# A retention and mixture-of-experts kernel: another order of the layers of the first seven expert slots, and of the loads that feed them

### What is the reference?

```python
x = x + retention(layernorm(x), Wq, Wk, Wv, Wg, Wo, gn)      # x: 2 x 1024 x 128, 8 heads
x = x + moe(layernorm(x))
# moe: 8 experts, each token goes to one
logits = x @ centroids.T
assign = argmax(logits)
xn = layernorm(x) * ln_g[assign] + ln_b[assign]
h  = relu(xn @ W1[assign] + b1[assign])                      # 128 -> 512
y  = x + h @ W2[assign] + b2[assign]                         # 512 -> 128
```

### What was edited?

On TensorE and ScalarE the layers of slots 0 to 6 are put in another order: between the first and second layer of a slot stands a layer of another slot, and slot 5, slot 6 and late slot 0 are woven in the same way. Slot 0's turn goes ahead of chunk 7's turn, in place of one of two spare matmuls. ScalarE takes slot 0's ReLU ahead of the inputs of slots 2 and 3, and the copy of a late slot's weights is split in two. SyncE's queue loads the weights of slots 0 and 1, then the rows of slots 0 to 4, then the weights of slots 2 to 4. VectorE's end of slot 6 goes behind late slot 0's ReLU.

```diff
--- before.py
+++ after.py
@@ -341,13 +341,15 @@
                 sp.dma_start(early_w[a][:, 1, :], w2_in.rearrange("p e c d -> p (e c d)")[:, ds(e * F, F)]).then_inc(early_w_in[a], 16)
 
             sp.wait_ge(early_plan, 1)
-            for a in range(EARLY):
+            for a in range(MID):
                 load_early_weights(a)
             first = [first_row(g) for g in range(EARLY)]
             for b in range(B):
                 sp.wait_ge(pay_out[b], 16 * (NC - 2))
             for g in range(EARLY):
                 load_rows(g, first[g])
+            for a in range(MID, EARLY):
+                load_early_weights(a)
             sp.wait_ge(mid_plan, 1)
             for a in range(EARLY, AHEAD):
                 load_early_weights(a)
@@ -649,23 +651,25 @@
                 copy_logits(n - 1, bankB)
                 for j in range(4):
                     weigh_heads(n, j)
+                early_input(0, experts[0])
                 copy_x2(n, bankB)
-                early_input(0, experts[0])
+                early_input(1, experts[1])
                 copy_logits(n, bankB)
-                for a in range(1, 4):
+                early_hidden(0, experts[0])
+                for a in range(2, 4):
                     early_input(a, experts[a])
-                early_hidden(0, experts[0])
-                early_input(4, experts[4])
                 early_hidden(1, experts[1])
                 act.wait_ge(mid_plan, 1)
                 for a in range(EARLY, AHEAD):
                     experts.append(act.value_load(expert_i[0:1, a:a + 1], min_val=0, max_val=E - 1))
-                for a in range(2, EARLY):
-                    early_hidden(a, experts[a])
-                for a in range(EARLY, AHEAD):
-                    early_input(a, experts[a])
-                for a in range(EARLY, AHEAD):
-                    early_hidden(a, experts[a])
+                early_input(4, experts[4])
+                early_hidden(2, experts[2])
+                early_hidden(3, experts[3])
+                early_input(5, experts[5])
+                early_hidden(4, experts[4])
+                early_input(6, experts[6])
+                early_hidden(5, experts[5])
+                return experts[6]
 
             act.wait_ge(pool_init, 2)
             act.activation(b1_cur[:, 0, :], half_row[:, 0:FC], ACT.Silu)
@@ -691,29 +695,40 @@
             with act.Fori(2, NC - 2) as n:
                 step(n, True, True)
             step(NC - 2, True, False)
-            last_step()
+            last_expert = last_step()
 
 
             act.wait_ge(plan_done, 1)
             for w in (w1_in_sem, w2_in_sem):
                 act.wait_ge(w, 16)
 
-            def fetch_weights(k):
+            def late_expert(k):
+                return act.value_load(expert_i[0:1, AHEAD + k:AHEAD + k + 1], min_val=0, max_val=E - 1)
+
+            def fetch_first(k, e):
 
                 j = k % RING
-                e = act.value_load(expert_i[0:1, AHEAD + k:AHEAD + k + 1], min_val=0, max_val=E - 1)
                 act.activation(w1_cur[:, j % 2, :], w1[:, ds(e * F, F)], ACT.Copy)
                 act.activation(b1_cur[:, j, :], b1[:, ds(e * FC, FC)], ACT.Copy).then_inc(w1_done, 1)
-                act.activation(w2_cur[:, j, :], w2[:, :, :, :].rearrange("p e c d -> p (e c d)")[:, ds(e * F, F)],
+
+            def fetch_second(k, e):
+
+                act.activation(w2_cur[:, k % RING, :], w2[:, :, :, :].rearrange("p e c d -> p (e c d)")[:, ds(e * F, F)],
                                ACT.Copy).then_inc(w2_done, 1)
 
-            fetch_weights(0)
-            fetch_weights(1)
+            late_experts = [late_expert(k) for k in range(2)]
+            fetch_first(0, late_experts[0])
+            early_hidden(6, last_expert)
+            fetch_first(1, late_experts[1])
+            for k in range(2):
+                fetch_second(k, late_experts[k])
             for k in range(LATE - 2):
                 if k >= 2:
                     act.wait_ge(y_mm, k - 1)
                 act.wait_ge(h_mm, k + 1)
-                fetch_weights(k + 2)
+                e = late_expert(k + 2)
+                fetch_first(k + 2, e)
+                fetch_second(k + 2, e)
 
 
         @block.tensor
@@ -982,11 +997,11 @@
                 for j in range(4):
                     mm = project_out_pair(n, j)
                 mm.then_inc(wo_mm, 1)
-                spare_matmuls(2)
+                spare_matmuls(1)
+                early_turn(0)
                 pe.wait_ge(lg_done, n)
                 turn_x2(n, bankB)
-                for a in range(2):
-                    early_turn(a)
+                early_turn(1)
                 logits(n, bankB)
                 early_first(0)
                 for a in range(2, 4):
@@ -994,11 +1009,18 @@
                 early_first(1)
                 rank_tokens(n, bankA)
                 totals(bankC[:, 0:E])
+                early_second(0)
+                early_first(2)
+                early_second(1)
                 early_turn(4)
-                early_second(0)
-                for a in range(1, EARLY):
-                    early_first(a + 1) if a + 1 < EARLY else early_turn(EARLY)
-                    early_second(a)
+                early_first(3)
+                early_second(2)
+                early_first(4)
+                early_turn(5)
+                early_second(3)
+                early_first(5)
+                early_second(4)
+                early_turn(6)
 
             pe.wait_ge(filled, 1)
             spare_matmuls(10, fill[:, 0:P], fill[:, 0:P])
@@ -1068,18 +1090,18 @@
                                    start=(c == 0), stop=(c == FC - 1))
                 mm.then_inc(y_mm, 1)
 
-            early_turn(EARLY + 1)
-            for a in range(EARLY, AHEAD):
-                early_first(a)
-            for k in range(MID):
-                turn_rows(k)
-                early_second(EARLY + k)
-            for k in range(LATE):
+            early_first(6)
+            turn_rows(0)
+            early_second(5)
+            turn_rows(1)
+            first_layer(0)
+            early_second(6)
+            turn_rows(2)
+            for k in range(1, LATE):
                 first_layer(k)
                 if k + 2 < LATE:
                     turn_rows(k + 2)
-                if k >= 1:
-                    second_layer(k - 1)
+                second_layer(k - 1)
             second_layer(LATE - 1)
 
 
@@ -1518,11 +1540,13 @@
                     eng.wait_ge(e_out[k % RING], 16 * (k // RING))
                 eng.tensor_tensor(eout[:, k % RING, :], bankU[1][k % 2][:, 0:HID], resid[:, k % RING, :], ALU.add).then_inc(eo_done, 1)
 
-            for k in range(2):
-                take_rows(k, late_experts[k])
-                finish_early(EARLY + k)
+            take_rows(0, late_experts[0])
+            finish_early(5)
+            take_rows(1, late_experts[1])
             for k in range(LATE):
                 hidden(k)
+                if k == 0:
+                    finish_early(6)
                 if k + 2 < LATE:
                     take_rows(k + 2, late_expert(k + 2))
                 if 1 <= k < LATE - 1:
```

### What does the profiler show before the change?

The page is one execution under the profiler, slowest core; times in us unless marked ns, Lnnn a source line. Parts: engine busy times, 40 slices in busy tenths (PEclk is TensorE's granted clock), DMA queues, the critical chain, the costliest instruction groups (busy, mean ns, idle before and its releaser), DMA issues.

```text
span 281.5 us, 7316 instructions
## 1 busy us (share of the span) xinstructions
PE 266.9 (95%) x2381; PEld 245.6 (87%) x2381; DVE 225.0 (80%) x811; ACT 161.7 (57%) x395; POOL 169.6 (60%) x177
## 2 busy tenths in 40 slices
PE   6899999999999999999999999999999889999990
PEld 6778878999998999889989998899989779899990
DVE  4889879998888697879687967888788985599990
ACT  3860675477448734972595268536746556766730
POOL 3483527843996198439825972797156555775552
PEclk9999999999999999999999999999999999999997
DMA  6999999999990001000100010000028175454200
GB/s 182 334 383 343 386 383 387 383 386 375 416 373 18 0 2 38 2 0 0 38 0 0 0 38 0 3 20 22 0 89 288 41 215 165 108 148 118 60 18 0
DMA packets 21373, 40.58 MB, mean 144 GB/s; under 512 B 2513, under 2 KB 8660, under 8 KB 20960
## 3 DMA queue, kind: packets, MB, share of 16 engines
q1 hardware_dynamic: 19840, 37.00, 38.1%
q0 software_dynamic: 1504, 3.22, 3.3%
HBM read 18.75 MB, written 21.92 MB: 144 GB/s over the span
## 4 chain that ended last, share of the span: by engine, by line
PE 61%; DVE 13%; POOL 13%; issue 7%; ACT 1%; POOLq 1%; DMA 1%; DVEq 0%; ACTq 0%
PE bankU L856 9%; PE bankA L835 8%; POOL out L519 7%; PE bankU L851 5%; PE bankU L793 4%; PE bankA L818 3%; PE bankB L818 2%; PE bankB L865 2%; POOL yT L406 2%; PE bankC L723 2%; DVE rot_sin L1125 2%; PE bankA L723 2%; PE bankA L724 2%; PE bankC L724 2%; PE bankA L725 2%
## 5 line engine op out<-in xcount | busy, mean ns | idle before, releaser
L406 POOL TENSOR_TENSOR yT<-yT,sg 128x512 f32<-128x512 f32 x27 | 34.6, 1302 | 46.2 <-ACT yT L576 37.8
L557 ACT ACTIVATE z<-bankU,small 128x128 f32<-128x128 f32 x124 | 45.5, 487 | 24.5 <-POOL small L395 24.5
L390 POOL TENSOR_TENSOR small<-small,half_row 128x8 f32<-128x8 f32 (+2 forms) x28 | 39.1, 1397 | 24.4 <-DVE small L1134 9.3
L576 ACT ACTIVATE yT<-bankU,gn 128x256 f32<-128x256 f32 x64 | 30.0, 574 | 13.7 <-PE bankU L793 13.7
L856 PE MATMUL bankU<-v_sb,prob 128*128 128x128 f32 x256 | 32.6, 281 | 0.0
L1131 DVE BATCH_NORM_STATS2 st_u<-bankU 128x6 f32<-128x128 f32 x128 | 26.9, 283 | 7.1 <-PE bankU L856 6.9
L856 PEld LDWEIGHTS bankU<-v_sb,prob 128*128 128x128 f32 x256 | 29.9, 192 | 1.8
L835 PE MATMUL bankA<-wo,yT 128*128 128x128 f32 x224 | 26.2, 275 | 0.0
L835 PEld LDWEIGHTS bankA<-wo,yT 128*128 128x128 f32 x224 | 25.6, 192 | 0.0
L569 ACT ACTIVATE sg<-bankD 128x512 f32<-128x512 f32 (+1 forms) x8 | 4.8, 598 | 33.1 <-PE bankD L725 33.1
L400 POOL TENSOR_TENSOR rot_q<-rot_q,rot_sin 128x512 f32<-128x512 f32 x16 | 21.0, 1310 | 4.4 <-DVE rot_sin L1125 4.4
(11 more groups left out here) (271 smaller groups left out, 770.2 us busy)
## 6 DMA issues: line engine op xcount, KB each, us to landing
bucket<-fill SPq DMA_DIRECT2D x8, 2112.0 KB, 20.5
w<-in_w SPq DMA_DIRECT2D x2, 2048.0 KB, 17.6
cst<-in_w SPq DMA_DIRECT2D x14, 256.0 KB, 3.4
w_raw<-bucket SPq DMA_DIRECT2D x23, 132.0 KB, 2.3
cst<-in_constants SPq DMA_DIRECT2D x1, 2304.0 KB, 12.7
w_raw<-in_wqkvg SPq DMA_DIRECT2D x6, 256.0 KB, 4.7
bucket<-fill SPq DMA_DIRECT2D x1, 924.0 KB, 18.2
cst<-in_constants SPq DMA_DIRECT2D x2, 384.0 KB, 5.4
```

What stands on the lines that cost most here:

```text
L390: return pool.tensor_tensor(out_ap, in_ap, half_row[:, 0:in_ap.shape[1]], ALU.pow)
L406: pool.tensor_tensor(y, y, sg[:, ds(n % 2, 1), 2 * j:2 * j + 2, :].rearrange("p a h n -> p (a h n)"), ALU.mult).then_inc(y_done, 1)
L557: a = act.activation(z[:, b, h * V:(h + 1) * V], bankU[b][h % 2][:, (h // 2) * V:(h // 2 + 1) * V], ACT.Identity, scale=rs_u[:, b, h:h + 1 ...
L576: a = act.activation(yT[:, h, :], bankU[j // 2][j % 2][:, (h % 2) * 256:(h % 2) * 256 + 256], ACT.Identity, scale=gn[:, 0, h:h + 1], bias= ...
```

### How fast was the old version?

| | before |
|---|---|
| median of 3 runs | 283.47 us (283.41 to 283.74) |
| profiled execution | 283.33 us, span 281.5 us |
| TensorE matmul busy (PE) | 266.9 us, 95% |
| VectorE busy (DVE) | 225.0 us, 80% |
| ScalarE busy (ACT) | 161.7 us, 57% |
| GpSimd busy (POOL) | 169.6 us, 60% |
| granted TensorE clock | 0.994 |

### Faster or slower?

The kernel now needs 1.5% more time.

The changed kernel takes 287.89 us in the median of four executions (286.30, 287.76, 288.02, 288.45), against 283.44 us for the kernel before beside it: 1.0147 times as long, 95% interval 1.0106 to 1.0188. The forecast was 284.1 us, 283.0 to 285.2. The profiled execution is the slowest of the four, 288.45 us with a span of 286.7 us, so its trace shows the loss at its largest. The mean clocks of the four are, in the same order, 0.994, 0.986, 0.992 and 0.986.

What follows compares the result with a forecast made beforehand. TensorE bounds from the last chunk's output projection on; slot 5's rows landing near 238.4 us plus layers, turns and waits put late slot 2 at 248.1 against 247.33, 0.7 us later: 284.1 us, range 283.0 to 285.2.

Steps and rivals of the forecast that it cites:

- the sum: From slot 5's turn at 238.4 us: nine layers 8.0, five turns 0.55, idle 0.75, ReLU waits 0.3, giving 248.1 us.
- the early rows had not been held up by the weights: SyncE's queue: early rows were issued at 224.49 us, long after their weights, when awaited bucket stores had landed.
- the delay of the queue: SyncE's queue: three slots' weights, 1.56 us each, push slot 5's rows back some 3.1 us, from 232.95 to near 236.1.
- slot 5's rows were given 2.3 us to land: Slot 5's row load: issued near 236.1 us, landing near 238.4.
- the gain of the new order: TensorE, 226 to 247 us: most of 1.9 us of short ScalarE waits and a 0.2 us spare matmul go.
- The wait behind slot 6's own turn: TensorE, slot 6's first layer right behind its turn: turn to input took 0.9 us, so about 0.75 us idle.
- TensorE's arrival at slot 5's turn: TensorE: one layer (0.9 us) less ahead, so it arrives near 237.0 us, before 237.84, and waits some 1.4 us.
- slot 2's weights, which were to land just in time: SyncE's queue: the moved weights of slots 2 to 4 should land just in time.
- The prediction's other side: Slot 5's rows in time or TensorE later at their turn: order keeps 0.7 us, 282.8 us; faster by over 0.2%: 0.18.
- the order of the layers by itself costs the time: Follow-up rival, old queue with new order: ScalarE's inputs and slot 6's turn cost the time, above 285.5 us; no chance given.
- it is only the number of bytes in flight, whatever their order: Follow-up rival, rows moved forward: late weights or full DMA engines, 230 to 240 us, keep it above 286 us; no chance given.

### Why the prediction named the right place and missed the size

The main cause, outright: the change puts the weight loads of slots 2 to 4 behind the early row loads in SyncE's queue, and thereby pushes the rows of slot 5 from an issue at 232.95 us to 237.48 us. They land at 240.6, and TensorE, which runs its stream in program order and is the bound here, stands still for them. With the queue alone put back the kernel took 283.56 us, with the queue alone changed in the kernel before it took 286.28 us, and the changed kernel takes 287.89 us. With only slot 5's and 6's rows moved ahead of their weights it took 285.01 us. The forecast had this mechanism and mis-sized it: slot 5's turn was put at 238.4 us and came at 240.65, and a fall of TensorE's clock behind the wait, worth 1.5 us in the profiled execution, had no term in the sum.

**Right: the early rows had not been held up by the weights.** In the kernel before they were issued at 224.49 us, 10 us after the last of the five slots' weights, because they wait for stores to land. In the changed kernel they go out at 224.90 us: nothing was gained by taking three slots' weights away from in front of them.

**Right in kind, too small: the delay of the queue.** The prediction took three slots at 1.56 us and moved the issue of slot 5's rows by 3.1 us to 236.1 us. Measured is 237.48, 4.5 us later than before. The queue lost 0.4 us at its start, 0.4 us in the five row loads (2.86 us instead of 2.42), 0.2 us between two slots' weights and 0.3 us ahead of the last rows. The 0.4 us at the start varies: in three other traces with all these weights ahead of the rows they were issued at 236.62, 236.94 and 236.94 us.

**Wrong: slot 5's rows were given 2.3 us to land.** That is the page's median over 23 row loads. These rows took 3.12 us in the changed kernel, and so their turn came at 240.65 us, not at 238.4. The crowd of weight loads is not shown to be the reason, though the DMA share was 0.99 at 363 GB/s there: in the kernel before, the same load took 3.6 us at a share of 0.77. It had landed at 236.5 us, 1.3 us ahead of its turn, and a delay of 4.5 us had only that to use up. The Trainium skill, "DMA: Bandwidth & Descriptors", section "Rules for kernel authors", says that spreading DMAs over several issuing engines saves issue time only, since all of them run on the same 16 DMA engines. The trace has a number for each side, 1.56 us of SyncE's queue for a slot's two weight loads and the share of 0.99; no run here spread the loads over several engines.

**Wrong: the gain of the new order.** The prediction said that the order takes away most of 1.9 us of short waits for ScalarE. Of these 1.9 us, 0.28 were for VectorE and 0.24 have no releaser in the trace. With the old queue and the new order the kernel took 283.56 us, and late slot 2's first layer came 0.12 us later than before, so the gain and the new waits cancel. One new wait, 0.8 us where ScalarE takes slot 4's input before slot 2's ReLU, was not in the sum. The wait behind slot 6's own turn was in it, at 0.75 us, and measured 0.70. From slot 5's turn to late slot 2 the sum had 9.7 us; at full clock it was 10.26. (Its terms add up to 9.6, and it counts five turns where six stand, 0.1 us.)

**Wrong, but without a price: TensorE's arrival at slot 5's turn.** It was expected at 237.0 us, one layer earlier than before, and came at about 238.6. With the old queue it came at 237.19. In the changed kernel slot 0's rows let it wait 0.74 us and delayed what followed by 0.8 us, and slot 2's weights, which were to land just in time, cost 0.6 us more (0.32 us shown as idle at the matmul, 0.5 at its weight load). All this lies ahead of rows that landed at 240.6 and only shortens the wait for them.

**Missing: the clock.** Behind the wait the granted clock was 0.50 for 3.4 us, and three layers took 4.3 us instead of 2.7. The prediction had no term for this. It is 1.5 us of the profiled execution: from slot 5's turn to late slot 2 it took 11.79 us instead of the 10.26 of the new order with the old queue. So late slot 2 at 252.44 us instead of the forecast 248.1 is made up of 1.4 us in the queue, 0.9 in the landing, 0.5 to 0.6 in the layers and their waits, and 1.5 in the clock, 4.3 in all. In a trace of the changed kernel with spare matmuls in the wait, where the clock stayed at 1.00, late slot 2 came 3.3 us later than in the kernel before, so the greater part of the loss does not need the clock. For the median its share is not shown. With the queue alone changed, executions took 285.3 us at a mean clock of 0.995 to 0.997 and 287.3 and 288.5 at 0.989, and with that wait filled none of six was above 286.7. But the changed kernel took 288.02 us once at 0.992, and with the wait filled it took 287.05 us in the median instead of 287.89, two executions still taking 287.5 at 0.993 and 0.994; none of these three was profiled, and what held them is open. The Trainium skill, "TensorE: Matmul & The Clock Gate", section "What's actually happening", gives the clock two levels, 1.2 and 2.4 GHz, and the window wholly inside the drop agrees, at 0.50.

**The rivals.** The prediction's other side, 282.8 us if the rows are in time, did not come out either: with the old queue they were in time, and the kernel took 283.56 us. That the order of the layers by itself costs the time is ruled out by the same run. The order does matter once the rows are late: from slot 5's turn to late slot 2 there are 9.07 us of work and waits in the old order and 10.26 in the new one, which may be why the same queue cost the old order 2.9 us in the median and the new one 4.5. That it is only the number of bytes in flight, whatever their order, is ruled out by 285.01 us with the same loads and two of them moved forward; the last 1.6 us are there as waits for slot 2's and slot 5's weights. The direction was forecast rightly, at a chance of 0.50, and by the right mechanism: 0.7 us of loss were expected and 4.5 measured.

### What carries over to other kernels?

One issuing queue in program order is a schedule: before something is moved behind a load that waits for a late event, count the queue time of all that then stands behind that event, down to the load with the least slack. Take the time to land from that load's own row, and not from a median over all loads of its kind. Ask first what the load that is pulled forward was waiting for; here it was a store's landing, so there was nothing to win. Look at how much work stands behind the load in the new order, for a late load costs what comes after it. And a wait of TensorE in a stretch that is otherwise full can cost more than its own length, 1.5 us more in the trace here, so a predicted stall wants a wider range on the slow side.

### What did the runs show of the hardware that had not been expected?

A stall of 1.9 us, with TensorE busy only 0.73 of 2 us, was followed by 3.4 us at a granted clock of 0.50. With the queue alone changed, a stall of 1.55 us was followed by none in one execution of 285.3 us, while others of the same kernel took 287.3 and 288.5 us at a mean clock of 0.989. Where the queue ran full, loads of 256 KB took about 4 us to land instead of 3.1. A row load of 132 KB took 2.2 us near 224 us, where the DMA engines had been idle, and 3.1 to 3.9 us at slot 5's place in the seven traces that show it, in the kernel before (3.6) as in the changed one (3.1).
